# First stage of a fused state-space and expert layer: one-time rows moved to GpSimd, a cast moved to ScalarE, a new order of the pair loop, and a count by signs

### What is the reference?

```python
mod = (silu(c) @ wmod).reshape(32, 6, 1, 128)            # sa, ca, ga, sb, cb, gb
ga, gb = ((2 * (g >= 0) - 1) * maximum(abs(g), 0.25) for g in (ga, gb))
h = layernorm(x) * (1 + ca) + sa
conv = conv_b + sum(shifted(h, k) * conv_w[k, 0] for k in range(4))
proj = conv @ Wp + bp                                    # 64 + 64 columns
b, c, u = softplus(proj[..., :64]), tanh(proj[..., 64:]), h @ Ws + bs
state = decay * state + dt * b_t * u_t                   # scan over 256 tokens; y = c * state
x = x + ga * (y @ Wo + bo)
h = layernorm(x) * (1 + cb) + sb
scores = softmax(h @ Wr + br)                            # 8192 x 64
# every expert's scores sorted in descending order, in groups of 64; the 2048 groups with the largest sums keep theirs
fs = where(mask, scores, 0); fs = fs / (fs.sum(-1) + 1e-6)
t = silu(h @ Wup + bup) * (h @ Wgate + bgate) * fs       # for each expert, 32 wide
x = x + gb * (t @ Wdown + fs @ bdown)
```

### Which lines change?

GpSimd prepares the gain rows and the router rows before its pair loop; VectorE keeps the sign and the size of the gains. ScalarE copies the raw gains out of PSUM and casts `h2` to its upper fp16 part. The lists of steps have new orders and lags. Four of the six weight pieces are split in the last turns. The count above the threshold becomes a sum of signs on ScalarE; the sum of signs, less the count of equals, is turned into the count on the pair of rows.

```diff
@@ GpSimd
+            def gain_rows():
+                rows = Chain(pool, row_step)
+                pool.wait_ge(early_in, 16)
+                mag, bias = gain_pair[:, 0:D], gain_pair[:, D:2 * D]
...
+                pool.wait_ge(rows_signed, 2)
+                rows.then_wait(G_TS(sign_row, sign_row, 1.0, None, ALU.subtract))
+                rows.then_wait(G_TT(sign_row, sign_row, mag, ALU.mult))
+                pool.wait_ge(params_in, N_PARAMS)
+                rows.add(G_TT(bias, sign_row, bo_rows, ALU.mult))
+                rows.then_wait(G_TS(mag, sign_row, -2.0, None, ALU.mult))
...
+                rows.then_wait(G_COPY(parts[0], both))
+                rows.then_wait(G_TT(left[1], both, parts[0], ALU.subtract))
+                rows.then_wait(G_COPY(parts[1], left[1]))
+                rows.then_wait(G_TT(left[2], left[1], parts[1], ALU.subtract))
+                rows.then_wait(G_COPY(parts[2], left[2]))
+                for h in range(2):
+                    G_TT(bias_rhs[:, h, :], three[:, 1, :], half_cols[:, h:h + 1].to_broadcast([3 * B, D]), ALU.mult
+                         ).then_inc(rows_ready, 1)
+            def router_rows():
+                rows = Chain(pool, br_step)
+                part = br_part.bitcast(BF16)[:, 0:E]
+                rows.add(G_TS(wr_sb[:], wr_sb[:], -1.0, None, ALU.mult))
+                rows.then_wait(G_TS(br_rest, br_in, -1.0, None, ALU.mult))
+                for k in range(2):
+                    rows.then_wait(G_COPY(part, br_rest))
+                    rows.then_wait(G_TT(br_in, part, later_part[:, k:k + 1].to_broadcast([3, E]), ALU.mult))
+                    rows.then_wait(G_TT(br_rest, br_rest, br_in, ALU.subtract))
+                rows.add(G_COPY(br_three, br_rest))
+                rows.then_wait(G_TS(bd_a[:], bd_a[:], W_SCALE, None, ALU.mult))
+                G_TS(bd_b[:], bd_b[:], W_SCALE, None, ALU.mult).then_inc(br_ready, 1)
+            gain_rows()
+            router_rows()
+            pool.wait_ge(rows_ready, 2)
+            pool.wait_ge(br_ready, 1)
@@ split
-                pool.wait_ge(h2_ready, i + 1)
-                nc.gpsimd.tensor_copy(pair_cols(h2_hi, i), h2[:]).then_inc(split_step, 1)
                 pool.wait_ge(split_step, i + 1)
...
-            run_pairs(pool, ((scan_input, 3), (split, 5), (softmax, 6)))
+            run_pairs(pool, ((softmax, 7), (split, 6), (scan_input, 3)))
@@ VectorE (gain_rows, gain_parts and router_rows are gone from it)
+            def sign_rows(i):
...
+                dve.wait_ge(rows_copied, 1)
+                V.tensor_scalar(sign_row, raw_rows, 0.0, 2.0, ALU.is_ge, ALU.mult).then_inc(rows_signed, 1)
+                setup.then_wait(V.scalar_tensor_tensor(mag, raw_rows, -1.0, raw_rows, ALU.mult, ALU.max))
+                V.tensor_scalar(mag, mag, 0.25, None, ALU.max).then_inc(rows_signed, 1)
...
-                (logits_max, 6), (lambda i: token_sums(i, 0), 0), (lambda i: token_sums(i, 1), 4),
-                (lambda i: token_stats(i, 1), 4), (lambda i: token_stats(i, 0), 0), (prepare, 0), (softmax_scale, 6),
-                (scan, 3), (scan_output, 3), (gate_wo, 3), (newton, 0, BEHIND), (clamp, 2),
-                (lambda i: norm(i, 1, xn2, tr3_done), 4), (lambda i: norm(i, 0, xn1, tr1_done), 0), (residual, 3),
-                (prepare_scan, 0), (gain_rows, 1), (gain_parts, 2), (router_rows, 4), (low_weights, 0, DEEPEST)))
+                (scan_output, 4), (newton, 1, BEHIND), (clamp, 3), (lambda i: norm(i, 1, xn2, tr3_done), 5),
+                (lambda i: norm(i, 0, xn1, tr1_done), 1), (gate_wo, 3), (logits_max, 6), (residual, 4),
+                (lambda i: token_sums(i, 1), 4), (lambda i: token_stats(i, 1), 4), (lambda i: token_sums(i, 0), 0),
+                (lambda i: token_stats(i, 0), 0), (prepare, 0), (low_weights, 0, DEEPEST), (softmax_scale, 6), (scan, 3),
+                (prepare_scan, 1), (sign_rows, 1)))
...
-            route.add(V.tensor_scalar(work[:], scores[:], thr, None, ALU.is_gt, ALU.add, accum_out=rc[:, 16:17]))
-            route.add(V.tensor_scalar(src[:], scores[:], thr, None, ALU.is_equal, ALU.add, accum_out=rc[:, 17:18]))
...
+            route.then_wait(V.tensor_scalar(src[:], scores[:], thr, None, ALU.is_equal, ALU.add, accum_out=rc[:, 17:18]))
+            V.tensor_scalar(rc[:, 18:19], rc[:, 17:18], -1.0, None, ALU.mult).then_inc(rsum_ready, 1)
...
@@ ScalarE
+            def cast(i):
+                s.wait_ge(h2_ready, i + 1)
+                A(pair_cols(h2_hi, i), h2[:], ACT.Copy).then_inc(split_step, 1)
...
-            run_pairs(s, ((keep_scores, 7), (affine2, 5), (softmax_exp, 6), (gates_out, 3), (root_guess, 0, BEHIND),
-                          (take_u, 2), (affine1, 1), (gates_exp, 2), (take_over, 2), (gates_log, 2),
+            run_pairs(s, ((cast, 6), (take_u, 3), (affine1, 2), (take_over, 3), (gates_exp, 3), (keep_scores, 7),
+                          (gates_log, 3), (softmax_exp, 6), (affine2, 5), (gates_out, 3), (root_guess, 0, BEHIND), (copy_rows, 0),
                           (high_weights, 0, DEEPEST)))
...
+            A(tick_s[:], one_c, ACT.Sign)
+            s.wait_ge(thr_ready, 1)
+            A(sort_b[:], scores[:], ACT.Sign, bias=rc[:, 11:12], accum_out=rc[:, 16:17]).then_inc(rsum_ready, 1)
@@ TensorE
-            run_pairs(pe, ((gain_products, 3), (project, 2), (turn1, 1), (router, 5), (attention_out, 3), (turn4, 6),
-                           (turn3, 4)))
+            run_pairs(pe, ((turn1, 2), (router, 6), (turn4, 7), (attention_out, 4), (turn3, 5), (project, 2),
+                           (gain_products, 2)))
@@ turns in which a weight piece is split, before (both parts) and after
-            return {3: [0], 4: [1], 6: [2], 7: [3], PAIRS + 1: [4], PAIRS + 2: [5]}.get(t, []) if isinstance(t, int) else []
+        high_at = {2: 0, 3: 1, PAIRS: 2, PAIRS + 1: 3, PAIRS + 2: 4, PAIRS + 3: 5}
+        low_at = {3: 0, 5: 1, PAIRS + 1: 2, PAIRS + 2: 3, PAIRS + 3: 4, PAIRS + 4: 5}
```

More of the change, by code:

```diff
@@ L14 @@
 P = 128
-HEAD = 5 + 34
+HEAD = 5 + 34 + 2
 CONSTS = ["ident", "ones", "same_half", "before", "from_half0", "shift_up", "pair_sum", "rank"]
@@ L103, in adaln_kernel @@
         three, bias_rhs = (lent(N + (6 + k) * D, D, 3 * B).bitcast(BF16).rearrange("p (m d) -> p m d", d=D) for k in range(2))
+        raw_rows = rest[0:B, 0:D]
         wo_half = lent(N + 8 * D, 2 * D).rearrange("p (h d) -> p h d", d=D)
@@ L145, in adaln_kernel @@
         rc = sb("rc", [P, 44])
+        tick_s = sb("tick_s", [P, 1])
         gw = sort_c[:, PT:PT + 6 * NG].rearrange("p (r q) -> p r q", r=6)
@@ L177, in adaln_kernel @@
         batch_eye, half_cols = cst[0:3 * B, 5:5 + B], cst[0:3 * B, 5 + B:5 + B + 2]
+        later_part = cst[0:3, 5 + B + 2:5 + B + 4]
         digits_c = cst[:, HEAD:HEAD + TRIALS].bitcast(I32)
@@ L187, in adaln_kernel @@
         zeroed, wsplit_done = sem("zeroed"), sem("wsplit_done")
-        rows_done, row_step, rows_ready, gains_done, gated, br_step, br_ready = (
-            sem(n) for n in ("rows_done", "row_step", "rows_ready", "gains_done", "gated", "br_step", "br_ready"))
+        rows_done, row_step, rows_copied, rows_signed, rows_ready, gains_done, gated, br_step, br_ready = (
+            sem(n) for n in ("rows_done", "row_step", "rows_copied", "rows_signed", "rows_ready", "gains_done", "gated", "br_step", "br_ready"))
         norm_step, root_step, guess_ready = sem("norm_step"), sem("root_step"), sem("guess_ready")
@@ L202, in adaln_kernel @@
         swap_in = [sem(f"swap_in{k}") for k in range(2)]
-        tie_ready, tie_done, rsum_ready, rsum_done, least_ready, row_ready, row_done, fs_ready = (
+        tie_ready, tie_done, rsum_ready, rsum_done, least_ready, row_ready, row_done, thr_ready, fs_ready = (
             sem(n) for n in ("tie_ready", "tie_done", "rsum_ready", "rsum_done", "least_ready", "row_ready", "row_done",
-                             "fs_ready"))
+                             "thr_ready", "fs_ready"))
         choose_step, rden_ready = sem("choose_step"), sem("rden_ready")
@@ L308, in low_part @@
                               ALU.subtract).then_inc(done, 1)
-        def piece_at(t):
-            return {3: [0], 4: [1], 6: [2], 7: [3], PAIRS + 1: [4], PAIRS + 2: [5]}.get(t, []) if isinstance(t, int) else []
+        high_at = {2: 0, 3: 1, PAIRS: 2, PAIRS + 1: 3, PAIRS + 2: 4, PAIRS + 3: 5}
+        low_at = {3: 0, 5: 1, PAIRS + 1: 2, PAIRS + 2: 3, PAIRS + 3: 4, PAIRS + 4: 5}
         def weight_piece(i):
@@ L423, in _ @@
             zeros.then_wait(nc.gpsimd.memset(ones_three, 1.0))
+            G_TT, G_TS, G_COPY = nc.gpsimd.tensor_tensor, nc.gpsimd.tensor_scalar, nc.gpsimd.tensor_copy
+            def gain_rows():
+                rows = Chain(pool, row_step)
+                pool.wait_ge(early_in, 16)
+                mag, bias = gain_pair[:, 0:D], gain_pair[:, D:2 * D]
+                rows.add(G_COPY(eye_half, batch_eye))
+                rows.add(G_TT(pick, batch_eye[:, 0:PAIRS], batch_eye[:, PAIRS:B], ALU.add))
```

(50 more changed lines are left out.)

### What does the profiler show before the change?

The page is one execution under the profiler, slowest core; times in us unless marked ns, Lnnn a source line. Parts: engine busy times, 40 slices in busy tenths (PEclk is TensorE's granted clock), DMA queues, the critical chain, the costliest instruction groups (busy, mean ns, idle before and its releaser), DMA issues.

```text
span 923.8 us, 15108 instructions
## 1 busy us (share of the span) xinstructions
PE 751.8 (81%) x3342; PEld 370.4 (40%) x3342; DVE 821.9 (89%) x1366; ACT 587.2 (64%) x1106; POOL 633.9 (69%) x555
## 2 busy tenths in 40 slices
PE   5688988679999999999999800001699999999998
PEld 3344545434444444444444300001245444444543
DVE  5899999769999999999999997997788888888874
ACT  2468787679999999999999800000355454455443
POOL 0235555559999999999999900000388888888986
PEclk9879999779999999999999955555699999999999
DMA  7310000015444445555544506600378898889840
GB/s 241 120 36 1 0 0 0 1 62 207 200 200 199 202 202 204 204 205 204 204 203 199 203 9 191 263 0 0 100 255 295 276 304 277 281 288 293 269 146 23
DMA packets 61664, 151.77 MB, mean 164 GB/s; under 512 B 6406, under 2 KB 27974, under 8 KB 61126
## 3 DMA queue, kind: packets, MB, share of 16 engines
q1 hardware_dynamic: 52646, 146.78, 44.1%
q10 hardware_dynamic: 8992, 4.71, 1.7%
HBM read 76.23 MB, written 71.30 MB: 160 GB/s over the span
## 4 chain that ended last, share of the span: by engine, by line
DVE 56%; PE 33%; issue 5%; ACT 3%; DMA 1%; DVEq 0%; POOL 0%; POOLq 0%; SPq 0%; ACTq 0%
DVE sort_a L707 9%; DVE high_banks L712 8%; DVE high_banks L710 8%; DVE sort_a L708 8%; PE low_banks L1302 6%; PE high_banks L1274 6%; PE high_banks L1279 4%; PE high_banks L1281 4%; PE high_banks L1280 4%; PE low_banks L1148 3%; DVE high_banks L720 1%; DVE high_banks L718 1%; DVE sort_c L613 1%; DVE sort_a L715 1%; DVE sort_a L716 1%
## 5 line engine op out<-in xcount | busy, mean ns | idle before, releaser
L307 POOL TENSOR_TENSOR sort_b<-sort_a,sort_b 128x512 f16<-128x512 f32 x192 | 227.0, 1211 | 161.2 <-ACT sort_b L1068 159.1
L462 POOL TENSOR_TENSOR h_ring<-h_ring,s_scan 128x512 f32<-128x512 f32 x256 | 325.4, 1278 | 11.5 <-ACT h_ring L1040 5.6
L1068 ACT ACTIVATE sort_b<-sort_a 128x512 f16<-128x512 f32 x192 | 113.9, 624 | 134.6 <-DVE sort_a L912 124.2
L1034 ACT ACTIVATE s_scan<-low_banks,par 128x512 f32<-128x512 f32 x256 | 176.0, 687 | 1.0
L1040 ACT ACTIVATE h_ring<-low_banks,par 128x512 f32<-128x512 f32 x256 | 176.0, 687 | 0.6
L1302 PE MATMUL low_banks<-sort_c,sel 128*128 (+1 forms) x256 | 98.3, 386 | 10.0 <-DVE sort_c L853 5.6
L1202 PE MATMUL low_banks<-h_hi,up_hi 128*128 (+1 forms) x256 | 97.5, 381 | 0.7 <-ACT scores L1015 0.7
L1203 PE MATMUL low_banks<-h_lo,up_hi 128*128 (+1 forms) x256 | 97.5, 381 | 0.0
L1204 PE MATMUL low_banks<-h_hi,up_lo 128*128 (+1 forms) x256 | 97.3, 380 | 0.0
L1202 PE MATMUL low_banks<-h_hi,gate_hi 128*128 (+1 forms) x256 | 97.3, 380 | 0.0
L1203 PE MATMUL low_banks<-h_lo,gate_hi 128*128 (+1 forms) x256 | 97.3, 380 | 0.0
(11 more groups left out here) (237 smaller groups left out, 1417.4 us busy)
## 6 DMA issues: line engine op xcount, KB each, us to landing
gated_up<-h_ring SPq DMA_DIRECT2D x128, 512.0 KB, 2.6
h_ring<-gated_up SPq DMA_DIRECT2D x32, 512.0 KB, 4.2
h_hi<-gated_up SPq DMA_DIRECT2D x32, 512.0 KB, 4.4
h_lo<-gated_up SPq DMA_DIRECT2D x32, 512.0 KB, 4.7
xres<-in_x SPq DMA_DIRECT2D x32, 128.0 KB, 2.4
up_hi<-gated_up SPq DMA_DIRECT2D x8, 512.0 KB, 4.2
up_lo<-gated_up SPq DMA_DIRECT2D x8, 512.0 KB, 5.0
gate_hi<-gated_up SPq DMA_DIRECT2D x8, 512.0 KB, 5.4
```

What stands on the lines that cost most here:

```text
L307: ops.tensor_tensor(act_lo[:, k % RING, :], act[:, k % RING, :], act_hi[:, k % RING, :], ALU.subtract).then_inc(done, 1)
L462: nc.gpsimd.tensor_tensor(h, h, silu_up[:, k % 4, :], ALU.mult).then_inc(gated_up, 1)
L1034: A(silu_up[:, k % 4, :], bank[k % 2][:], ACT.Silu, bias=bup_c[:, k:k + 1], scale=1.0 / W_SCALE).then_inc(silu_done, 1)
```

### What were the times without the change?

| | before |
|---|---|
| median of 3 runs | 924.49 us |
| profiled execution, its own time | 925.59 us |
| span of the profile | 923.8 us |
| VectorE, TensorE, GpSimd, ScalarE busy over the span | 89%, 81%, 69%, 64% |
| busy from 115 to 138 us: VectorE, TensorE, ScalarE, GpSimd | 22.62, 20.09, 18.56, 11.63 us of 23 |
| residual of two pairs that follow each other, start in the chain of waits | 117.94 and 126.77 us |
| first sort instruction of VectorE | 193.70 us |
| share of the chain that ended last: VectorE, TensorE, issue, ScalarE | 56%, 33%, 5%, 3% |

### What was expected?

The prediction took the kernel to be bound by VectorE until the last pair leaves the first stage. From 924.5 us it took 10 (loop), 4 (rows) and 4 (count) to reach nearly 906 us, range 895 to 917 us, 8 times in 10.

### Did it help?

New time over old: 0.9821, so faster.

The changed kernel takes 908.14 us (908.04 to 908.24) against 924.52 us (924.0 to 925.2): ratio 0.9821, 95% interval 0.9809 to 0.9834. The profiled span falls from 923.8 to 906.2 us.

A forecast was written before the change was run, and what follows sets the result against it.

The forecast's parts named there:

- Bound by VectorE until the sort, so what the first stage saves arrives in full: First stage, even part: VectorE busy 22.62 of 23 us, and the sort is also VectorE's, so savings reach the end in full.
- The loop turns get shorter, 10 us: First-stage pair loop: fewer VectorE waits for GpSimd, at most 1.20 us a pair; counted 0.75 us over about 13 pairs.
- A floor of about 8 us for a turn: Pair loop: TensorE's busy time (7.7 us a pair) and the chain from clamp to scan leave little below 8 us.
- Rows off VectorE, 4 us: Start of first stage: router and gain rows, some 9 us, leave VectorE; with a later first scan, 4 us gained.
- Weight pieces in the drain, no charge: Last turns: the moved weight pieces fall where VectorE waits anyway, so they cost nothing.
- The count, 4 us: Counting above the threshold: the 4.48 us pass runs on ScalarE beside the equal-count, so about 4 us go.
- The way to a slower kernel: Pair loop: GpSimd holds SBUF during scan and output, 0.8 us on 16 pairs; late first scan 10 us; 943 us.
- The chances: Whole kernel: faster 0.90, same 0.04, slower 0.06.
- operations with two tensors in SBUF: Pair loop: claimed VectorE waits for GpSimd whenever it reads two operands from SBUF; scan's output 1.20 against 0.42 us.

### Why the total was right and its largest term was not

The kernel fell from 924.5 to 908.1 us, near the 906 us forecast. **The main cause is that one-time work left VectorE's first turns: with the gain and router rows and the weight pieces put back in their old places the kernel took 916.39 us, 8.25 us more, half of the 16.4 us gained. ScalarE's cast gave 4.0 us (920.40 against 916.39 us in the kernel with the one-time work put back) and the sign count 3.9 us (912.50 us with both counts on VectorE; 0.8 of those 4.4 us lie ahead of the sort, where the kernels are the same).** The new order gave little by itself: the kernel with only order, lags and count left took 920.40 us, 4.3 us under the 924.7 us of before, which is the count and 0.4 us; its sort starts 2.0 us earlier than before.

- *Bound by VectorE until the sort, so what the first stage saves arrives in full.* Right where it matters. VectorE's first sort instruction moved from 193.70 to 180.00 us, and the span fell by these 13.7 us and by 3.9 us behind. In the drain VectorE is not the bound (busy for 27.28 of 40.52 us before), but nothing was lost there.
- *The loop turns get shorter, 10 us: the step that failed.* A turn took 8.83 us before and 8.96 us after (from residual to residual, pairs 9 to 13). The forecast took from the trace that VectorE waits for GpSimd, which is right, and then assumed that the new order puts GpSimd's subtract and softmax product beside operations on PSUM. It doesn't. The subtract starts 0.2 us after ScalarE's cast ends, at 117.82 us in one turn, while VectorE is in the last of three small Newton steps of the norm, on SBUF; that step took 1.15 us instead of 0.17, and so in six turns running. With the subtract cut to one column the clamp, on PSUM, starts 0.24 us behind it, so the subtract comes only some 0.2 us too early. The wait of 1.20 us on the scan's output and the first Newton step became one of 0.98 us on the last, 0.15 us left on the scan's output, and a gap of some 0.1 us ahead of that output. The new order without ScalarE's cast even made a turn longer, 9.30 us; the cast brought it back to 8.96.
- *A floor of about 8 us for a turn.* It held, and a collision, not another engine, kept the turn above it: with the subtract cut to one column a turn took 8.11 us and the kernel 900.27 us. From 69 to 138 us of that run TensorE was busy for 66.66 of 69 us.
- *Rows off VectorE, 4 us.* Somewhat high: put back alone they cost 2.7 us (910.86 us), 3.5 us at the start of the sort. The 5.06 us that the router's rows took before held about 2.5 us of waits for GpSimd; put back into the new order, with GpSimd idle, they took 2.5 us.
- *Weight pieces in the drain, no charge.* Right for the drain: from pair 13's residual to the sort it took 40.52 us before and 40.20 after. What the forecast left out is that the pieces left the start: with the pieces put back in their old turns the kernel took 915.37 us, 7.2 us more. Each of two turns with a piece of the gate weights then lasted 10.9 instead of 8.9 us, 1.2 us for the piece and 0.9 us of wait for ScalarE's half of it. This is the largest single part of the gain. How it divides between the move to the drain and the new distance of a turn between the two halves is not shown.
- *The count, 4 us.* Right: 3.9 us behind the sort's start. VectorE's pass for the equals takes 4.48 us, as the pass that left did, and ScalarE's pass of 3.71 us beside it costs nothing.
- *The way to a slower kernel: the softmax product beside the scan and its output, 0.8 us a pair, and a first scan 10 us late.* The product did run there, but the scan kept its 0.66 us and its output took 0.57 us, 0.15 more than with GpSimd still; the first scan started at 28.19 us, 0.5 us later than before.

So the sum came out by luck: a term of 10 us that did not exist was made up by the pieces (7.2 us alone), which had no term, and by a cast (4.0 us) that had none of its own. The chances were too sure as well: with a margin of 2% for a faster kernel, the fall of 1.8% counts as the same time, which was given 0.04, and the 906 us forecast, a fall of 2.0%, lies on the margin itself.

### What carries over to other kernels?

In a software pipeline one-time work in the first turns is paid on the engine that bounds them, with the wait for the half that another engine does; in the drain, where that engine waits anyway, it can be free (40.52 us from pair 13's residual to the sort before, 40.20 with two more pieces in it). Before you count on an order that hides one engine's port use beside another's PSUM work, follow what releases the hidden instruction, and when: here the end of ScalarE's cast set the place, not the subtract's rank in GpSimd's list, and being some 0.2 us too early cost 0.98 us a turn. When several parts of a change each remove a wait, undo them one by one and in pairs: the rows (2.7 us) and the pieces (7.2 us) together were worth 8.25, not 9.9 us. And look where a difference arises: 0.8 us between two kernels lay in a stage that was the same in both.

### What did the runs show of the hardware that was not expected?

The waits of VectorE on GpSimd are not limited to operations with two tensors in SBUF, as the forecast had it. In the kernel before, a cast of 3x64 with one source took as long as the GpSimd instruction that it met. Timeline before:

```profile
48.83 0.66 DVE L577 CAST sort_b<-sort_b 3x64 bf16<-3x64 f32 x1
...
50.88 1.16 POOL L444 TENSOR_TENSOR h_lo<-h,h_hi 128x512 f16<-128x512 f32 x1
50.90 1.18 DVE L581 CAST sort_b<-sort_b 3x64 bf16<-3x64 f32 x1
...
52.66 0.18 DVE L581 CAST sort_b<-sort_b 3x64 bf16<-3x64 f32 x1
```

The same cast takes 0.18 us alone and 1.18 us beside the subtract. In the drain after the change four steps of a norm, one tensor operand each, took 1.95 us while a subtract ran (169.00 us), and 1.10 us elsewhere.

And GpSimd and VectorE take turns. With the cast back on GpSimd, which then has the softmax product, the cast and the subtract in a row, VectorE gets one operation in between two of them and waits out the next: the scan's output between product and cast, one Newton step (0.17 us) between cast and subtract, while the steps before and behind that one take 0.57 and 1.09 us. GpSimd waits too: its cast took 0.80 us there, against 0.61 us early in the same run. How small an operation is doesn't matter for what the meeting costs: a Newton step on 128x8 lost 0.98 us beside a subtract and a cast of 3x64 1.00 us, where the scan's output on 128x256 had lost 0.78 us in the kernel before. When they started, 1.13, 1.14 and 0.92 us of GpSimd's instruction were left.
